# Attention and routed experts on one core: deeper order of expert products, the last routing in pieces, and the first two groups' routing placed first

## The chip, the cores and the metric

The kernel runs on 1 core of one Trainium2 chip. The time is the device time of one execution in microseconds (us). Matrix products run on TensorE (PE in the profile), elementwise work and reductions on VectorE (DVE), activations and copies out of PSUM on ScalarE (ACT), indirect transfers are issued by GpSimd (POOL), plain transfers by SyncE (SP) and by ACT.

## The reference, cut to what matters

There are 64 tiles of 128 tokens of width 128. First comes a cross attention with a residual, then a routed feed-forward with a residual:

```python
x = x + xattn(layernorm(x), ctx)           # 16 heads of 8, 77 keys per tile
h = layernorm(x)
scores = sigmoid(h @ gate_w.T)             # 64 experts in 8 groups of 8
choice = scores + gate_bias
# best 4 groups by the sum of their two best, then the best 8 experts of those
rw = 2.5 * topk_scores / (sum(topk_scores) + 1e-20)
routed = sum_e rw[:, e] * (silu(h @ Wg[e].T) * (h @ Wu[e].T)) @ Wd[e].T   # I = 88
shared = silu(h @ Sg.T) * (h @ Su.T) @ Sd.T
x = x + routed + shared
```

## The kernel before, in words

**Two stages and two streams of indirect transfers.** The 64 tiles stand in 16 groups of 4. The attention stage goes tile by tile through `slot(g, u, ...)`, a software pipeline in which PE, ACT and DVE each have their own list of what they do in slot u of group g. Two groups behind, DVE also does the routing of a group: `route_scores`, `route_groups`, `route_masked`, `route_top` choose the experts, PE counts with them in `ranks` (into PSUM), and `route_pages`, `route_slots` turn the ranks into row numbers, the tile `slots`. As soon as the slots of a group stand, POOL sends the group's normed rows to DRAM, sorted by expert (`routed_rows`): `scatter(g)`, 4 x 8 indirect transfers. After all 16 scatters it fetches the experts' results back, `gather(g)`, again 32 indirect transfers a group, into a ring of 6 buffers (`back_ring`). POOL works strictly in that order: 512 scatters, then 512 gathers.

**The expert stage.** Rows lie in pages of 128 rows, each page of one expert. There are 640 pages, 4 to a step, so 160 steps. The first 448 pages (112 steps) take the rows of the first 12 groups, the other 192 pages those of the last 4. In a step PE transposes four pages (`turn`), multiplies them with gate and up weights (`gate_up`, into the PSUM tile `PG`), transposes the product of the two halves back (into `PH`) and multiplies with the down weights (`down`, into `PY`). ACT does the sigmoid of `PG` (`gate_out`) and the copies `rows_across` (into `b_xt`) and `b_ht`; DVE does `inner` (two multiplications out of `PG` into `b_h`) and `scaled` (`PY` into `ring_y`); SP loads the rows of a step (`load_rows`) and stores its results (`store_rows`). `PG` has one buffer, so `gate_up(j+1)` waits until `inner(j)` is done (semaphore `d_bh`). From step 24 on a group's shared expert goes through too, spread over 8 steps: two pairs of products at places 1 and 4 (`SH_UP`), the down product at place 6, on DVE the pairs of multiplications at places 2 and 5 (`SH_GATE`), the addition at place 7.

**Combining.** `combine(n)` waits on DVE for the 8 gathered rows of tile n, adds them up in three additions (512, 256, 128 wide) and adds the scaled sum to the residual. The list `BACK_STEP` says behind which step it stands on DVE. POOL's gather of tile n+6 needs the buffer of tile n and so waits for that combine (`d_fin`). `gather(g)` waits until 8(g+3) steps have been stored, 8(g+5) from group 12 on.

**What holds the steps back in SP's list.** SP waits for the scatters of 12 groups ahead of step 0, and for the scatters of all 16 groups ahead of the loads of step 24.

## Time and profile before

| | |
|---|---|
| median of 3 runs (lowest to highest) | 1467.84 us (1466.01 to 1468.62) |
| time of the profiled execution | 1468.25 us |
| its span, first to last instruction | 1466.5 us |
| busy: PE, DVE, ACT, POOL | 1195.2, 920.0, 654.1, 989.9 us |
| indirect transfers on POOL | 512 scatters, then 512 gathers |
| PE in 40 slices, tenths | 6989988888888888947888888888888888888800 |
| POOL in 40 slices, tenths | 1017677777777777777756777777777677457775 |
| first transposes of the expert stage on PE | start at 639.75 us |
| `gate_up` starts 72 steps apart | 802.50 and 1137.52 us |
| DMA engines busy, in windows of 40 us from 820 to 1060 us | 0.62 to 0.67 |
| last `down` on PE | starts at 1392.05 us |

A POOL at 7 tenths is one that issues one transfer after the other: each counts as busy for 0.96 us and the next starts 0.30 us later. In the rows below a bracket says how long the engine was idle before the row and what ended it.

### The profile page before, as it was taken

The page shows a single profiled execution, that of the slowest core. Times are in us where ns is not written, and L with a number is a line of the kernel's source. Part 1 is how long each engine was busy: PE and PEld are TensorE (multiplying, and loading weights), DVE is VectorE, ACT ScalarE, POOL GpSimd, SP SyncE. Part 2 cuts the span into 40 slices and gives each one's busy share as a digit, 9 for nine tenths or more (in the row PEclk, how much of TensorE's full clock was granted, in tenths as well). Part 3 has the DMA queues.
Part 4 walks back from the last instruction along what each step waited for, and adds up shares of the span by engine and source line. Part 5 has one row for each costly group of instructions (what it writes and reads, how often), then busy time and mean ns, then how long its engine had stood idle before and what let it go on. Part 6 is the DMA issues. An engine that isn't in the chain of part 4 may idle for free.

```text
span 1466.5 us, 35381 instructions
## 1 busy us (share of the span) xinstructions
PE 1195.2 (82%) x12256; PEld 930.5 (63%) x12257; DVE 920.0 (63%) x2741; ACT 654.1 (45%) x1374; POOL 989.9 (67%) x1045
## 2 busy tenths in 40 slices
PE   6989988888888888947888888888888888888800
PEld 3656666666666665637767777777777777777700
DVE  5467777877877776866434556565655555656621
ACT  5656666666666655422433333333333333333300
POOL 1017677777777777777756777777777677457775
PEclk9999999999999999978999999999999999999955
DMA  9953333333333392134656666666666666556521
GB/s 311 244 137 118 114 122 122 122 122 122 122 121 121 115 287 70 61 103 138 183 158 169 173 181 181 179 179 177 174 173 180 170 171 172 156 155 184 164 74 48
DMA packets 244545, 222.69 MB, mean 152 GB/s; under 512 B 24811, under 2 KB 200288, under 8 KB 244064
## 3 DMA queue, kind: packets, MB, share of 16 engines
q1 hardware_dynamic: 200218, 145.20, 33.5%
q0 software_dynamic: 32768, 67.17, 16.2%
q10 hardware_dynamic: 11430, 8.67, 2.0%
q8 instruction: 72, 1.18, 0.3%
q14 instruction: 57, 0.47, 0.1%
HBM read 95.11 MB, written 125.83 MB: 151 GB/s over the span
## 4 chain that ended last, share of the span: by engine, by line
PE 33%; POOL 28%; DVE 15%; issue 13%; ACT 6%; DVEq 3%; DMA 1%; POOLq 0%; SPq 0%
POOL routed_rows L471 22%; PE banks L1312 11%; DVEq L712 3%; PE banks L1322 3%; PE banks L1332 3%; DVE arena L1046 2%; DVE arena L1044 2%; PE banks L1145 2%; POOL route_space L487 2%; POOL rows_space L487 2%; ACT arena L666 2%; POOL arena L487 2%; ACT arena L660 2%; PE banks L1165 2%; PE banks L1347 2%
## 5 line engine op out<-in xcount | busy, mean ns | idle before, releaser
L471 POOL DMA_INDIRECT routed_rows<-rows_space,slots x512 | 492.9, 963 | 252.5 <-issue 251.3
L1312 PE MATMUL banks<-wall,arena 128*128 x1280 | 240.8, 332 | 42.8 <-issue 25.0
L1044 DVE TENSOR_TENSOR arena<-arena,banks 128x352 f32<-128x352 f32 x160 | 83.2, 520 | 285.2 <-ACT arena L666 282.7
L1312 PEld LDWEIGHTS banks<-wall,arena 128*128 128x128 f32 x1280 | 198.1, 194 | 82.1 <-issue 82.0
L487 POOL DMA_INDIRECT arena<-expert_out,slots x176 | 169.0, 960 | 95.5 <-issue 52.1
L564 ACT ACTIVATE arena<-banks 77x512 f32<-77x512 f32 x256 | 137.9, 588 | 186.3 <-PE banks L1165 173.4
L487 POOL DMA_INDIRECT route_space<-expert_out,slots x176 | 168.6, 958 | 60.4 <-issue 53.6
L660 ACT ACTIVATE arena<-banks 128x512 f32<-128x512 f32 x160 | 95.6, 597 | 218.6 <-PE banks L1303 216.0
L487 POOL DMA_INDIRECT rows_space<-expert_out,slots x160 | 154.6, 966 | 51.4 <-issue 48.1
L1322 PE MATMUL banks<-wall,arena 88*128 x1280 | 172.2, 278 | 1.3 <-ACT arena L675 0.8
L1322 PEld LDWEIGHTS banks<-wall,arena 88*128 88x128 f32 x1280 | 163.0, 193 | 4.7 <-issue 3.8
L666 ACT ACTIVATE arena<-banks 128x356 f32<-128x356 f32 x160 | 74.8, 467 | 182.4 <-PE banks L1312 182.4
L1332 PE MATMUL banks<-ident,arena 128*88 128x128 f32 x640 | 101.8, 282 | 62.3 <-DVE arena L1046 61.8
L772 DVE TENSOR_REDUCE row_min<-banks 128x8 f32<-128x616 f32 x128 | 101.6, 794 | 70.5 <-PE banks L1145 68.5
L1165 PE MATMUL banks<-arena 64*77 64x128 f32 x2048 | 139.7, 276 | 5.4 <-ACT arena L564 5.4
L1165 PEld LDWEIGHTS banks<-arena 64*77 64x77 f32 x2048 | 118.2, 146 | 31.5 <-issue 12.9
L675 ACT ACTIVATE arena<-banks 88x512 f32<-88x512 f32 x160 | 94.4, 590 | 66.7 <-PE banks L1332 63.3
L1332 PEld LDWEIGHTS banks<-ident,arena 128*88 128x88 f32 x640 | 65.7, 124 | 88.3 <-DVE arena L1046 87.6
L1145 PE MATMUL banks<-arena 64*128 64x308 f32 x512 | 103.0, 479 | 12.6 <-DVE row_min L772 12.6
L1054 DVE TENSOR_TENSOR arena<-banks,arena 128x512 f32<-128x512 f32 x160 | 109.3, 683 | 3.5 <-PE banks L1322 2.1
L1303 PE MATMUL banks<-ident,arena 128*128 128x128 f32 x640 | 97.4, 275 | 5.2 <-DMA arena<-routed_rows 5.2
L1303 PEld LDWEIGHTS banks<-ident,arena 128*128 128x128 f32 x640 | 77.1, 142 | 23.5 <-issue 21.4
(171 smaller groups left out, 1803.5 us busy)
## 6 DMA issues: line engine op xcount, KB each, us to landing
routed_rows<-zeros SPq DMA_DIRECT2D x20, 2048.0 KB
arena<-routed_rows SPq DMA_DIRECT2D x160, 256.0 KB
expert_out<-arena SPq DMA_DIRECT2D x160, 256.0 KB
routed_rows<-rows_space,slots POOLq DMA_INDIRECT x512
normed_t<-xn_t ACTq DMA_DIRECT2D x16, 256.0 KB
arena<-normed_t SPq DMA_DIRECT2D x16, 256.0 KB
out<-xres ACTq DMA_DIRECT2D x15, 256.0 KB, 2.5
wall<-in_Wg SPq DMA_DIRECT2D x1, 2816.0 KB
```

The lines of the kernel that those rows point to most:

```text
L471: nc.gpsimd.indirect_dma_start(out=routed_rows, out_offset=bass.IndirectOffsetOnAxis(ap=slots[:, g, u, k:k + 1], axis=0), in_=rows[r][:, u ...
L487: nc.gpsimd.indirect_dma_start(out=back_ring[b][:, k * D:(k + 1) * D], out_offset=None, in_=expert_out[0:steps * G * P, :], in_offset=bass ...
L564: nc.scalar.activation(probs_t[0:SK, i * 512:(i + 1) * 512], T[b][0:SK, :], ACT.Exp, scale=-1.0).then_inc(a_exp, 1)
L660: nc.scalar.activation(b_xt, PX, ACT.Copy).then_inc(a_bx, 1)
L1044: v.tensor_tensor(h_v, b_sig[r][:, :, :, 0:I], PG[:, :, :, 0:I], ALU.mult)
L1054: v.tensor_tensor(ring_y[r], PY.rearrange("p (u d) -> p u d", d=D), sc, ALU.mult).then_inc(d_by, 1)
L1145: last = mm(banks[:, b, 0:QH * SK], q_t[p][rws, h, u * P:(u + 1) * P], k_bd[p][rws, h, u, :, :].rearrange("r j k -> r (j k)"), start=True, ...
L1165: last = mm(T[b][0:SK, j * P:(j + 1) * P], k_bd[p][rws, x, u, j, :], q_t[p][rws, x, u * P:(u + 1) * P], start=True, stop=True)
L1303: last = nc.tensor.transpose(PX[:, u * P:(u + 1) * P], rin[r][:, u, 0:D], ident[:, :])
L1312: last = mm(banks[:, u // 2, (u % 2) * WGU:(u % 2 + 1) * WGU], b_xt[:, u * P:(u + 1) * P], wflat[:, bass.ds(ex[u], WST)][:, 0:WGU], start= ...
L1322: last = mm(PY[:, u * D:(u + 1) * D], b_ht[0:I, u * P:(u + 1) * P], wflat[0:I, bass.ds(ex[u], WST)][:, WGU:WST], start=True, stop=True)
L1332: last = nc.tensor.transpose(PH[0:I, u * P:(u + 1) * P], b_h[:, u * I:(u + 1) * I], ident[:, :])
```

## The change

It has these parts.

1. **Order of the expert products on PE.** The step was `turn(j+1)`, transposes of `b_h` for j, `gate_up(j+1)`, `down(j)`. It becomes `gate_up(j+1)`, `turn(j+2)`, transposes for j, `down(j-1)`. `b_h` and `b_ht` get a second buffer, in tiles that the attention stage has left. ACT and DVE follow: `gate_out(j+1)` ahead of `rows_across(j+2)`, and `scaled(j-1)` behind `inner(j+1)`.
2. **SP's waits.** Steps 24 to 111 no longer wait for the last 4 groups' scatters; that wait stands ahead of step 112. The first loads wait for the last attention scores (`p_st`) and no longer for the last residual (`a_res`).
3. **The last group's routing** is cut into pieces, one behind each of the expert steps 3 to 17. Its slots stand behind step 13 and no longer behind step 3.
4. **Split sums.** `combine` becomes `combine_first` (the 512 wide addition) behind one step and `combine_rest` behind the next; `BACK_STEP` goes from 30 + 2.3(n+1) to 36 + 2.5(n+1), rounded up. Before, 8 tiles are combined behind the last step, now 15.
5. **The first two groups.** `routed_first` puts the whole routing of groups 0 and 1 in one block on DVE; the weights' sum, the normalisation of tile n-2, the statistics and the second half of the minima stand behind it. For group 1 PE's `ranks` is placed early in the slot (`early_rank`).

```diff
-LAST_TOP, LAST_PLACES, LAST_TABLE = 0, 3, 4
-LAST_RANKS = 2
+LAST_ROWS, LAST_NORMED, LAST_LOGITS, LAST_RANKS = 0, 1, 2, 9
+FIRST_STEPS = PORTION_PAGES[0] // G
...
+        b_ht = [b_ht0, xn[:, :]]
+        b_h = [b_h0, xn_t[:, 0:G * I]]
...
-        BACK_STEP = [30 + -(-23 * (n + 1) // 10) for n in range(NT)]
+        BACK_STEP = [36 + -(-25 * (n + 1) // 10) for n in range(NT)]
...
-            sp.wait_ge(a_res, NT)
+            sp.wait_ge(p_st, 2 * NT)
...
             sp.wait_ge(s_norm, 16 * NG)
+            expert_loads(SHARED_FROM)
+            with sp.Fori(SHARED_FROM + 1, FIRST_STEPS // 8) as i:
+                expert_loads(i)
             for r in range(ROWS_RING):
                 sp.wait_ge(s_scat[r], 16 * G * K * NG // ROWS_RING)
-            expert_loads(SHARED_FROM)
-            with sp.Fori(SHARED_FROM + 1, SHARED_FROM + NG) as i:
+            with sp.Fori(FIRST_STEPS // 8, SHARED_FROM + NG) as i:
...
+            def routed_first(g):
+
+                n = G * (g + 2)
+                route_masked(g)
+                route_top(g)
+                least(n, 0)
+                route_pages(g)
+                route_slots(g)
+                attn_norm(n - 2)
+                dve.wait_ge(a_res, n - 2)
+                tile_stats(n - 3, 1)
+                least(n, 1)
+                drain()
+                route_sum(g)
+                token_stats(g + 4)
...
-                scaled(j)
+                if j > 0:
+                    scaled(j - 1)
...
                     if BACK_STEP[n] == j:
-                        combine(n)
+                        combine_first(n)
+                    if BACK_STEP[n] + 1 == j:
+                        combine_rest(n)
...
                     scores(s, u, p, 0)
+                if early_rank is not None:
+                    ranks(early_rank)
                 if three:
                     project(s - 3)
...
-                if more:
-                    turn(j + 1, lap if q % RING < RING - 1 else lap + 1, (q + 1) % RING)
+                if more > 0:
+                    gate_up(j + 1)
+                if more > 1:
+                    turn(j + 2, lap, (q + 2) % RING)
                 pe.wait_ge(d_bh, j + 1)
...
-                if more:
-                    gate_up(j + 1)
-                down(j)
+                if not first:
+                    down(j - 1, (q - 1) % 2)
```

**PE in slot 0 of group 3**, where the routing of group 1 falls due. Before, behind the scores of tile 12 (`arena` 128x308) come the projection of tile 9, the weighted values of tile 10 and the scores across of tile 11:

```order
L1145 MATMUL banks<-arena 128x308 [waits d_sub,a_bd,a_q]
L1145 MATMUL banks<-arena 128x308
L1189 MATMUL banks<-bo_sb,ones_e 128x128 [waits a_res,d_ao]
L1190 MATMUL banks<-xres,ident 128x128
L1191 MATMUL banks<-wo_sb,ao_t 128x128
L1181 MATMUL banks<-arena 32x128 [waits a_min,d_ao,a_exp]
```

In the changed kernel the ranks (out of `chosen`) stand between the scores and the projection:

```order
L1248 MATMUL banks<-arena 128x308 [waits d_sub,a_bd,a_q]
L1248 MATMUL banks<-arena 128x308
L1317 MATMUL banks<-chosen,upper 128x64 [waits a_es,d_chosen]
L1317 MATMUL banks<-chosen,upper 128x64
L1319 MATMUL banks<-chosen,ones_bf 128x64
...
L1322 MATMUL banks<-chosen,ones_bf 128x64 x4
L1292 MATMUL banks<-bo_sb,ones_e 128x128 [waits a_res,d_ao]
L1293 MATMUL banks<-xres,ident 128x128
```

The wait for `d_chosen` moved ahead of the projection and all behind it; before, it stood in the next slot.

**PE in an expert step** of the loops. Before, the transposes of `b_h` (88x128) wait for DVE's `d_bh`, and `gate_up` (128x177) stands behind them:

```order
L1303 MATMUL banks<-ident,arena 128x128 [waits s_rin2]
L1303 MATMUL banks<-ident,arena 128x128 x3
L1332 MATMUL banks<-ident,arena 88x128 [waits d_bh]
L1332 MATMUL banks<-ident,arena 88x128 x3
L308 TENSOR_LOAD tile_exp
L1312 ISA [waits d_bh,a_bx]
L1312 MATMUL banks<-wall,arena 128x177
```

In the changed kernel `gate_up` is the first to wait for `d_bh`; the rows' transposes, the transposes of the step before it and a `down` (88 rows, 128x128) follow:

```order
L1420 ISA [waits d_bh,a_bx]
L1420 MATMUL banks<-wall,arena 128x177
...
L1411 MATMUL banks<-ident,arena 128x128 [waits s_rin1]
L1411 MATMUL banks<-ident,arena 128x128 x3
L1443 MATMUL banks<-ident,xn_t 88x128 [waits a_bht,d_bh]
L1443 MATMUL banks<-ident,xn_t 88x128 x3
L311 TENSOR_LOAD tile_exp
L1430 ISA [waits d_by,a_bht]
L1430 MATMUL banks<-wall,arena 128x128
```

The products that need no result of the current `gate_up` now stand between one `gate_up` and the next.

**DVE in the expert steps**, one combine. Before, its four instructions stand in one place behind `scaled` (128x512 out of PSUM):

```order
L1054 TENSOR_TENSOR arena<-banks,arena 128x512 [waits s_yst0,p_by]
L1062 TENSOR_TENSOR rows_space<-rows_space 128x512 [waits s_back4]
L1062 TENSOR_TENSOR rows_space<-rows_space 128x256
L1062 TENSOR_TENSOR rows_space<-rows_space 128x128
L1065 SCALAR_TENSOR_TENSOR xres<-rows_space,out_scale,xres 128x128
```

In the changed kernel they stand behind two steps:

```order
L1118 TENSOR_TENSOR arena<-banks,arena 128x512 [waits s_yst1,p_by]
L1125 TENSOR_TENSOR rows_space<-rows_space 128x512 [waits s_back4]
L1108 TENSOR_TENSOR arena<-arena,banks 128x352 [waits a_bsig]
L1110 TENSOR_TENSOR arena<-arena,banks 128x352
L1118 TENSOR_TENSOR arena<-banks,arena 128x512 [waits s_yst2,p_by]
L1125 TENSOR_TENSOR rows_space<-rows_space 128x256
L1125 TENSOR_TENSOR rows_space<-rows_space 128x128
L1138 SCALAR_TENSOR_TENSOR xres<-rows_space,out_scale,xres 128x128
```

The two multiplications of the next `inner` (128x352) came between the first addition and the rest.

## Rows read from the trace of the kernel before

**Rows 1.** Timeline of POOL: start us, us, instruction, idle before it.

```profile
102.66 1.14 POOL L471 DMA_INDIRECT routed_rows<-rows_space,slots  x1 [90.48 <-issue]
...
150.17 0.96 POOL L471 DMA_INDIRECT routed_rows<-rows_space,slots  x1 [6.57 <-issue]
...
773.09 0.98 POOL L487 DMA_INDIRECT arena<-expert_out,slots  x1 [15.53 <-DMA expert_out<-arena]
...
1173.75 0.94 POOL L487 DMA_INDIRECT route_space<-expert_out,slots  x1 [5.25 <-DVE xres L1065]
...
1248.22 0.94 POOL L487 DMA_INDIRECT rows_space<-expert_out,slots  x1 [2.97 <-DVE xres L1065]
...
1295.20 0.94 POOL L487 DMA_INDIRECT arena<-expert_out,slots  x1 [26.93 <-DMA expert_out<-arena]
...
1456.14 0.94 POOL L487 DMA_INDIRECT route_space<-expert_out,slots  x1 [0.30 <-issue]
```

**Rows 2.** Timeline of DVE, routing of group 0, and the slots of group 2.

```profile
82.73 1.72 DVE L787 RECIPROCAL route_space<-route_space 128x256 f32<-128x256 f32 x1
...
91.19 0.29 DVE L842 TENSOR_SCALAR chosen<-route_space 128x256 bf16<-128x256 f32 x1
...
95.59 0.22 DVE L859 TENSOR_TENSOR over<-banks,room 128x64 f32<-128x64 f32 x1
...
101.43 0.18 DVE L896 TENSOR_SCALAR slots<-places 128x32 int32<-128x32 f32 x1
...
124.30 0.80 DVE L772 TENSOR_REDUCE row_min<-banks 128x8 f32<-128x616 f32 x1 [2.75 <-PE banks L1145]
...
186.50 0.18 DVE L896 TENSOR_SCALAR slots<-places 128x32 int32<-128x32 f32 x1
```

**Rows 3.** Timeline of PE, slot 0 of group 3.

```profile
127.13 0.48 PE L1189 MATMUL banks<-bo_sb,ones_e 1*128 1x128 f32 x2
...
134.67 0.40 PE L1154 MATMUL banks<-ident,row_min 128*16 128x128 f32 x4
```

**Rows 4.** Busy time by window: PE, PEld, DVE, ACT, POOL, granted clock, DMA, GB/s.

```profile
92.00:94.00 2.00, 1.22 (x13) 0.88 (x12) 1.93 (x3) 0.00 (x0) 0.00 (x0) 0.50 0.89 343
```

**Rows 5.** Timeline of PE, one plain expert step and the start of the next.

```profile
842.67 1.46 PE L1312 MATMUL banks<-wall,arena 128*128 x8 [0.21 <-issue]
843.97 1.06 PE L1322 MATMUL banks<-wall,arena 88*128 x8
844.86 0.60 PE L1303 MATMUL banks<-ident,arena 128*128 128x128 f32 x4
845.84 0.64 PE L1332 MATMUL banks<-ident,arena 128*88 128x128 f32 x4 [0.38 <-DVE arena L1046]
846.64 1.46 PE L1312 MATMUL banks<-wall,arena 128*128 x8 [0.16 <-issue]
```

**Rows 6.** Timeline of PE, products of the shared expert.

```profile
835.49 1.95 PE L1347 MATMUL banks<-sd_w,arena 88*128 88x128 f32 x16
...
848.83 1.02 PE L1341 MATMUL banks<-arena,sg_w 128*88 128x512 f32 x2
...
850.55 0.60 PE L1303 MATMUL banks<-ident,arena 128*128 128x128 f32 x4
850.98 0.60 PE L1332 MATMUL banks<-ident,arena 128*88 128x128 f32 x4
```

**Rows 7.** Timeline of DVE: shared pair, combine; then `inner` and `scaled`.

```profile
832.59 0.67 DVE L1078 TENSOR_TENSOR arena<-arena,banks 88x512 f32<-88x512 f32 x1
...
833.94 1.58 DVE L1062 TENSOR_TENSOR route_space<-route_space 128x512 f32<-128x512 f32 x3
835.60 0.35 DVE L1065 SCALAR_TENSOR_TENSOR xres<-route_space,out_scale,xres 128x128 f32<-128x128 f32 x1
...
844.66 0.52 DVE L1044 TENSOR_TENSOR arena<-arena,banks 128x352 f32<-128x352 f32 x1 [1.70 <-ACT arena L666]
...
845.70 0.68 DVE L1054 TENSOR_TENSOR arena<-banks,arena 128x512 f32<-128x512 f32 x1
```

**Rows 8.** Chain that ended last, 700 to 830 us: start, us, what.

```profile
759.61 3.75 DMA arena<-routed_rows
```

More of the change, by code:

```diff
@@ L955, in slot @@
                 if u == 3:
-                    if stats_of:
+                    if stats_of and g not in (1, 2):
                         token_stats(g + 3)
@@ L1015, in _ @@
             slot(2, 3, 0)
-            group(3, 1)
+            routed_first(1)
+            slot(3, 1, 1, pages_of=None)
+            slot(3, 2, 1)
+            slot(3, 3, 1)
             for i2 in range(2, NG // 2 - 2):
@@ L1025, in _ @@
             slot(NG, 1, 0, new=False)
-            slot(NG, 2, 0, new=False, two=False, tokens=False)
-            route_scores(NG - 1)
-            route_groups(NG - 1)
+            dve.wait_ge(a_res, NT)
+            tile_stats(NT - 1, G - 1)
             def out_scales():
@@ L1054, in scaled, with fold @@
                 v.tensor_tensor(ring_y[r], PY.rearrange("p (u d) -> p u d", d=D), sc, ALU.mult).then_inc(d_by, 1)
[L1056 to L1058 removed]
+            def fold(n, halves):
                 part = back_ring[n % BACK_RING]
[L1060 removed]
+                for half in halves:
                     w = half * D
@@ L1103, in _ @@
                     if BACK_STEP[n] == j:
-                        combine(n)
+                        combine_first(n)
+                    if BACK_STEP[n] + 1 == j:
+                        combine_rest(n)
+            scaled(STEPS - 1)
             for n in range(NT):
                 if BACK_STEP[n] >= STEPS:
-                    combine(n)
+                    combine_first(n)
+                if BACK_STEP[n] + 1 >= STEPS:
+                    combine_rest(n)
         @block.tensor
@@ L1221, in ranks, with slot @@
                 last.then_inc(p_rank, 1)
-            def slot(g, u, i2, p, new=True, one=True, two=True, three=True, nextp=True, route=True, rank=None):
+            def slot(g, u, i2, p, new=True, one=True, two=True, three=True, nextp=True, route=True, rank=None,
+                     early_rank=None):
                 s = G * g + u
@@ L1289, in _ @@
                 slot(2, u, 1, 0)
-            group(3, 1, 1)
+            slot(3, 0, 1, 1, early_rank=1)
+            for u in range(1, G):
+                slot(3, u, 1, 1)
             for i2 in range(2, NG // 2 - 1):
@@ L1314, in gate_up, with down @@
                 last.then_inc(p_bgu, 1)
-            def down(j):
+            def down(j, half):
                 ex = read_four(mybir.EngineType.PE, j * G)
@@ L1352, in _ @@
             pe.wait_ge(s_tab, 16)
-            pe.wait_ge(a_res, NT)
             turn(0, 0, 0)
-            normed2_across(NG - 1)
             gate_up(0)
-            logits(NG - 1)
+            turn(1, 0, 1)
             def expert_steps(i, shared=True, last=False):
                 for q in range(8):
-                    expert_step(8 * i + q, 2 * i + q // RING, q, i - SHARED_FROM if shared else None,
-                                more=not last or q < 7)
+                    expert_step(8 * i + q, 2 * i + (q + 2) // RING, q, i - SHARED_FROM if shared else None,
+                                more=min(2, 7 - q) if last else 2, first=isinstance(i, int) and i == 0 and q == 0)
+                    if isinstance(i, int) and i == 0 and q == LAST_NORMED:
+                        normed2_across(NG - 1)
+                    if isinstance(i, int) and i == 0 and q == LAST_LOGITS:
+                        logits(NG - 1)
                     if isinstance(i, int) and 8 * i + q == LAST_RANKS:
```

140 lines of the change are left out of this document (99 added, 41 removed).

## The prediction

> **What bounds the kernel now.** I read the page's 40 slices first: PE is busy over 80% nearly everywhere, POOL stands at 7 tenths from its first transfer to its last. So I went to POOL's timeline [rows 1]. 480 scatters lie between 150.17 and the end of the last one (773.09 less 15.53 of idle is 757.6): 607.4 us, 1.265 us each. The gathers run from 773.09 to 1456.14; with 34.3 us of idle taken out (below) 648.8 us for 511, 1.270 each. 1024 transfers at that pace are 1298 of the 1466.5 us. The rest is the head up to 102.66, the holes, and the end: 1466.5 - 1456.14 = 10.4 us from the last gather to the last instruction. So POOL sets the time, in each stretch in which nothing keeps it waiting; PE's waits count only where they make a hole in POOL.
>
> The holes, each less the usual 0.30 us between two transfers [rows 1]: 6.3 ahead of group 1; 15.2 ahead of the first gather, which waits for stored results; 4.9 and 2.7, where it waits for a combine; 26.6 at 1295.20, where group 12's gather waits for 136 stored steps. The last four make 49.4 us. Their cause is one: PE's steps stop for the last scatters (they wait for them from step 24 on) and go on at 4.65 us a step (802.50 to 1137.52 for 72 steps).
>
> **The change part by part.**
>
> *SP's waits.* Steps 24 to 111 go on while POOL still scatters. Ahead of the last scatter's end there is time for more than 24 steps (estimate below), so the first gather finds its results: -15.2.
>
> *Order on PE.* A plain step takes 846.64 - 842.67 = 3.97 us now, and PE waits 0.38 us in it for `inner` [rows 5]. PE's own work is 1.30 (`gate_up`) + 0.89 (`down`) [rows 5] + 0.43 (`turn`, where the next product follows it without a wait) [rows 6] + 0.43 for the other transposes, taken as equal: 3.05. The loop through `PG` can't be faster than `gate_up`, sigmoid, `inner`: `inner` starts 844.66 - 842.67 = 1.99 after `gate_up` and PE goes on at 845.84, so 3.17 us [rows 5, 7]. In the new order everything else fits under that loop. I take 3.2; bounds 3.17 and 3.97 (no gain). The shared expert adds 850.55 - 848.83 = 1.72 twice and about 1.8 of the row's 1.95 once in 8 steps [rows 6]: 8 x 3.2 + 5.2 = 30.8.
>
> *Split sums and DVE.* In a new step `scaled(j-1)` starts when `down(j-1)` ends, about 3.25 after `gate_up`, and holds DVE for 0.60 (its 0.68 overlaps the next), until 3.9. The next `inner` can start at 3.2 + 1.99 = 5.2. The window of 1.3 takes a first addition (about 0.7 of the 1.58) or the rest (about 0.9 + 0.3) [rows 7]: no cost in a plain step. Behind a shared pair (833.94 - 832.59 = 1.35) it doesn't fit: DVE is free at 5.25, and a piece delays `inner`, and with it PE, by 0.7 or 1.2. Pieces stand behind 4 steps of 5, so two pairs in 8 steps cost 1.6, the group's addition (0.7) another 0.4. Together 32.8, or 4.1 us a step. (The same count for the order of before gives 8 x 3.97 - 0.8 + 5.2 + 1.1 = 37.3 for 8 steps; 8 x 4.65 = 37.2 is what the trace has.)
>
> *BACK_STEP.* It puts the combine of tile 48 behind the last step, and POOL's tile 54 waits for it, so 10 tiles are left for the time after the last step. With one tile in 2.5 steps, 10.3 us, against 8 x 1.27 = 10.2 us on POOL, neither waits long for the other. Expert work begins some 12 us later than now (below); its first transposes, at 639.75 now, no longer wait the last 3 to 4 us for a load, so they start near 647; I estimate 20 us for the first four steps, which share DVE with the last normalisation, and 3.4 for each of the next 20 with the routing pieces: step 24 near 735, step 160 at 735 + 128 x 4.1 + 8 x 3.2 = 1286. POOL at its own pace is at tile 54 at 767 + 54 x 10.16 = 1316. So there are 25 us to spare, and the holes of 4.9, 2.7 and 26.6 close: -34.2.
>
> *Last routing in pieces.* The slots of group 15 come behind step 13, near 706; POOL wants them at 767 - 40 = 727. Cost nothing. The cover is 20 us; beyond it, each us counts.
>
> *First two groups.* Group 0's block runs 82.73 to 101.6; with 1.2 of statistics ahead, 0.9 of sums and 2.5 of normalisation and minima moved behind, its slots come 4.6 us earlier, and so does the first scatter. That alone is worth nothing: POOL comes to group 2 with its slots late. These stand at 186.7 [rows 2], so that POOL would take them from 188, and they move with PE. Here lies the cost. In slot 0 of group 3 PE goes from 127.13 on with other work [rows 3]; now it stands there in `ranks`, waiting for `chosen`. DVE is through with the minima at 125.1 (124.30 + 0.80) and needs 91.48 - 82.73 = 8.75 for the choice [rows 2]: 133.9, so PE stands for 6.8 us, and the projection, the weighted values and all scores are queued behind. Pages and slots (95.59 to 101.6, 6.0 us [rows 2]), 0.8 and 2.4 us of minima and normalisation follow: the second minima of tile 12 come at 143.1. The product that waits for them stands at 134.67 now [rows 3]: 8.4 later. Group 0's block holds PE 1.3 us longer in the same way. And the idle costs clock: after PE's 2.4 us wait for group 0's `chosen` the granted clock stood at 0.50 (1.2 of 2.4 GHz) for about 6 us [rows 4], half of which is lost, 3 us, and now two such waits lie on PE's path. Against that some 1.4 us of PE waits and moved ranks. Between 8 (no clock lost) and 15 I take 12: slots of group 2 at 198.7, their scatter 1.3 later at 200.0. Now it starts at 150.17 + 32 x 1.265 = 190.6. So POOL is 9.4 us later from there on: +9.4. Bounds: -2.7 (PE catches up, the slots stay at 186.7) and +12.4.
>
> *The sum.* 1466.5 - 15.2 - 34.2 + 9.4 = 1426.5 of span. The profiled execution's own time is 1.75 over its span and 0.4 over the median of the runs: 1427.8, say **1428 us**. By the bounds of the first groups' part alone 1416 to 1431.
>
> **The rivals.**
>
> *POOL isn't slowed at the start.* PE may work off its delay before group 2's slots fall due. For it: DVE's total work is the same. Against: DVE itself waits for PE there (2.75 us at 124.30 [rows 2]), so PE has no reserve. 1416 us.
>
> *Steps bound the end.* If a shared step takes more than 4.3 us (1286 + 25 for the end of step 160), each further 0.1 adds 12.8 us. The load of expert numbers (`tile_exp`) that now stands between the transposes and `down`, or `inner` queued behind more DVE work than counted, could do it: 0.2 more would give 1454.
>
> *The new schedule without the faster step: slower than now.* With 4.65 us a step the last step ends at 735 + 128 x 4.65 + 8 x 3.8 = 1361; the combine of tile 48, 80 gathers of 1.27 and the end of 10.4 follow: 1361 + 5 + 100.3 + 10.4 = 1477 of span, 1478 us. It decides from 4.57 us a step on. For it: the wait that goes is only 0.38 us, and the loop through `PG` stays. Against: the count that gives today's 37.2 gives 32.8.
>
> *Rows come late.* SP's store of a step now waits one step longer (for `scaled(j-1)`), `turn` comes one step earlier, and SP's list holds the load behind the store and, at each eighth step, behind the wait for the shared pair. There the load is issued about 0.8 us into a step and its `turn` comes 3.2 + 1.3 + 0 to 1.2 later, 4.5 to 5.7. A landing takes 3.75 [rows 8]: just in time. Twice as long would cost about 3 us in 8 steps, 0.37 a step: 4.47 against the 4.3 from which steps bound the end, and 0.17 x 128 = 22, 1450 us. For it: the DMA engines are already 62 to 67% busy in the expert stage. Against: that is no full queue, and PE waits for no load between 802 and 1137. The Trainium skill (DMA: Bandwidth & Descriptors, section "Issuing engines are not separate DMA queues") says that transfers started by SP, ACT and POOL run on the same 16 DMA engines and interleave. By that rule loads get slower as steps and indirect transfers move closer together, which speaks against this change; no row of before shows them so close.
>
> **How the numbers follow.** The forecast has 0.62, POOL not slowed 0.12, steps bound the end (1434 to 1466) 0.12, late rows 0.06, slower than now 0.06; 0.02 is left for no change. Its own range is 1420 to 1433; 8 in 10, with the second case and the lower half of the third and fourth, is 1413 to 1454. A difference of 0.2%, 3 us, is about what a measurement of this kernel can tell. Faster 0.90, same 0.03, slower 0.07.
>
> **What would show it.** Right: no hole over 2 us in POOL between 205 and the last gather; a first gather some 1.3 us behind the last scatter, near 767; PE standing 6 to 7 us ahead of `ranks` near 135; about 33 us for 8 steps; `gate_up` no longer behind DVE for more than 0.2 us in a plain step. Wrong: POOL waiting for `xres` of a combine over and over (steps too slow), PE waiting for loaded rows, a hole ahead of group 15's scatters, or group 2's slots at 187.

## The result, and the profile after

The changed kernel takes 1429.14 us (median of 4 runs, 1426.27 to 1431.02) against 1466.92 for the kernel before: a ratio of 0.974 (95% interval 0.9718 to 0.9762). The forecast was 1428. The profiled execution has a span of 1424.5 us.

POOL's timeline of the changed kernel (start us, us, instruction, idle before it and what ended it) answers to [rows 1]:

```profile
97.95 1.14 POOL L476 DMA_INDIRECT routed_rows<-rows_space,slots  x1 [85.72 <-DMA routed_rows<-zeros]
...
146.79 0.96 POOL L476 DMA_INDIRECT routed_rows<-rows_space,slots  x1 [8.07 <-issue]
...
200.13 0.96 POOL L476 DMA_INDIRECT routed_rows<-rows_space,slots  x1 [12.77 <-DVE slots L943]
...
766.03 0.95 POOL L476 DMA_INDIRECT routed_rows<-rows_space,slots  x1 [0.30 <-issue]
767.29 0.98 POOL L492 DMA_INDIRECT arena<-expert_out,slots  x1 [0.30 <-issue]
...
1414.16 0.94 POOL L492 DMA_INDIRECT route_space<-expert_out,slots  x1 [0.30 <-issue]
```

From 200.13 on there is no hole left. The four holes of before (15.2, 4.9, 2.7 and 26.6) are gone. Group 1 still waits for its slots, and now group 2 does too, so that POOL is at group 2 9.5 us later than before (190.6). The forecast of the span was 1426.5, and its three terms are all there: -15.2, -34.2, +9.5. The measured span is 2 us below it, and 1.9 of these are two more holes of before that the prediction didn't list (POOL, before):

```profile
1097.81 0.94 POOL L487 DMA_INDIRECT route_space<-expert_out,slots  x1 [1.27 <-DMA expert_out<-arena]
...
1226.44 0.94 POOL L487 DMA_INDIRECT route_space<-expert_out,slots  x1 [1.18 <-issue]
```

With these taken out too a gather took 1.266 us before, not the prediction's 1.270, and it takes the same now: (1414.16 - 767.29) / 511 = 1.266. DVE's slots of groups 0 and 2 ([rows 2]: 101.43 and 186.50) stand at

```profile
96.72 0.18 DVE L943 TENSOR_SCALAR slots<-places 128x32 int32<-128x32 f32 x1
...
199.04 0.18 DVE L943 TENSOR_SCALAR slots<-places 128x32 int32<-128x32 f32 x1
```

the first 4.7 us earlier, the second 12.5 later.

PE in plain expert steps, which answers to [rows 5]:

```profile
711.37 1.46 PE L1420 MATMUL banks<-wall,arena 128*128 x8
712.67 0.60 PE L1411 MATMUL banks<-ident,arena 128*128 128x128 f32 x4
713.10 0.60 PE L1443 MATMUL banks<-ident,arena 128*88 128x128 f32 x4
713.54 1.06 PE L1430 MATMUL banks<-wall,xn 88*128 x8
714.73 1.46 PE L1420 MATMUL banks<-wall,arena 128*128 x8
```

No row has a bracket, so PE waits for no other engine in a plain step. The step takes 3.36 us (714.73 - 711.37) where it took 3.97. From `down` to the next `gate_up` it is 1.19 us, of which `down` itself needs 0.89 (as in [rows 5]); 0.30 goes by without a wait that the profile names. Steps with the shared expert, by DVE's `scaled` 15 x 8 steps apart, and the last `scaled` of all:

```profile
787.24 0.69 DVE L1118 TENSOR_TENSOR arena<-banks,arena 128x512 f32<-128x512 f32 x1
...
1264.85 0.69 DVE L1118 TENSOR_TENSOR arena<-banks,arena 128x512 f32<-128x512 f32 x1 [0.15 <-PE banks L1430]
...
1285.75 0.69 DVE L1118 TENSOR_TENSOR arena<-banks,arena 128x512 f32<-128x512 f32 x1 [0.84 <-PE banks L1430]
```

(1264.85 - 787.24) / 15 = 31.8 us for 8 steps, against 37.2. PE does wait once for loaded rows, which no term of the sum had (PE's timeline; then the busy time by window, with the granted clock, as in [rows 4]):

```profile
728.21 1.46 PE L1420 MATMUL banks<-wall,arena 128*128 x8 [0.17 <-issue]
...
731.57 1.46 PE L1420 MATMUL banks<-wall,arena 128*128 x8
741.40 1.12 PE L1411 MATMUL banks<-ident,arena 128*128 128x128 f32 x4 [8.36 <-DMA arena<-routed_rows]
...
744.87 2.57 PE L1420 MATMUL banks<-wall,arena 128*128 x8
```

```profile
741.00:747.00 6.00, 5.60 (x24) 5.54 (x25) 0.69 (x1) 1.19 (x2) 4.56 (x5) 0.50 0.75 236
747.00:753.00 6.00, 5.87 (x44) 5.55 (x43) 3.17 (x6) 3.06 (x6) 4.70 (x5) 0.93 0.69 189
```

The `gate_up` behind the one at 731.57 is that of step 24. It would have come at 731.57 + 3.36 = 734.9 and comes at 744.87, and the one behind it comes at 749.33 and not at 738.3: 8.36 us of waiting and 6 us at a granted clock of 0.50 cost 11 us together. The transposes at 741.40 wait for the first load of step 24. SP's queue shows what stands ahead of it:

```profile
725.44 0.39 SPq L395 DMA_DIRECT2D expert_out<-arena  x1
726.08 0.37 SPq L373 DMA_DIRECT2D page_words<-t_exp_i  x1
737.08 0.26 SPq L376 DMA_DIRECT2D tile_exp<-page_words  x1
737.39 0.37 SPq L383 DMA_DIRECT2D arena<-normed_t  x1
737.80 0.43 SPq L389 DMA_DIRECT2D arena<-routed_rows  x1
```

SP writes the second table of expert numbers (`page_words`), waits 11 us for it to land, reads it back, and only then loads rows. Yet POOL has no hole behind it: the 11 us cost nothing.

Early on, in slot 0 of group 3 ([rows 3] before), PE of the changed kernel stands ahead of the ranks. Its product of tile 12's second minima (`row_min`) comes 13.8 us later than before (134.67). It has no bracket: PE comes to it without a wait, busy until then with what was queued behind the ranks, while DVE had ended those minima at 146.87 + 0.78 = 147.65 (PE, then DVE):

```profile
130.55 0.79 PE L1248 MATMUL banks<-arena 64*128 64x308 f32 x4
138.17 0.29 PE L1317 MATMUL banks<-chosen,upper 128*128 128x64 bf16 x2 [6.83 <-DVE chosen L875]
...
148.48 0.40 PE L1257 MATMUL banks<-ident,row_min 128*16 128x128 f32 x4
```

```profile
146.87 0.78 DVE L781 TENSOR_REDUCE row_min<-banks 128x8 f32<-128x616 f32 x1
```

### The profile page after: what moved, and what is told of

Same layout as the page of the kernel before. It is cut to its first block, busy times and chain, and to the rows that moved or that the text cites. A ratio compares the mean times of both kernels' runs of the same rounds, so it can differ in the third digit from the quotient of the medians.

```text
span 1424.5 us, 35497 instructions
## 1 busy us (share of the span) xinstructions
PE 1157.3 (81%) x12256; PEld 940.3 (66%) x12257; DVE 928.6 (65%) x2741; ACT 640.2 (45%) x1376; POOL 989.9 (69%) x1045
## 4 chain that ended last, share of the span: by engine, by line
PE 45%; DVE 20%; POOL 13%; issue 9%; ACT 5%; DVEq 5%; DMA 2%; another core or an unknown queue 0%; SPq 0%; POOLq 0%
PE banks L1420 10%; PE banks L1430 7%; DVEq L721 5%; POOL rows_space L492 4%; POOL arena L492 4%; POOL route_space L492 4%; PE banks L1248 4%; PE banks L1411 3%; PE banks L1443 3%; PE banks L1268 3%; PE banks L1284 3%; DVE row_min L781 3%; PE banks L1228 2%; ACT arena L542 2%; ACT rows_space L583 2%
## 5 line engine op out<-in xcount | busy, mean ns | idle before, releaser
L1420 PE MATMUL banks<-wall,arena 128*128 x1280 | 232.0, 324 | 32.9 <-DVE arena L1110 16.2
L1108 DVE TENSOR_TENSOR arena<-arena,banks 128x352 f32<-128x352 f32 x80 | 41.7, 521 | 91.1 <-ACT arena L671 90.1
L1411 PEld LDWEIGHTS banks<-ident,arena 128*128 128x128 f32 x640 | 80.3, 142 | 11.2 <-DMA arena<-routed_rows 9.6
L1430 PE MATMUL banks<-wall,xn 88*128 x640 | 85.6, 277 | 1.0 <-DVE arena L1118 1.0
L1430 PE MATMUL banks<-wall,arena 88*128 x640 | 84.6, 275 | 0.2 <-issue 0.2
L1108 DVE TENSOR_TENSOR xn_t<-arena,banks 128x352 f32<-128x352 f32 x80 | 41.6, 520 | 63.3 <-ACT arena L671 61.9
L1430 PEld LDWEIGHTS banks<-wall,xn 88*128 88x128 f32 x640 | 78.6, 193 | 1.4 <-issue 1.4
L1430 PEld LDWEIGHTS banks<-wall,arena 88*128 88x128 f32 x640 | 77.8, 192 | 0.4 <-issue 0.4
```

The lines of the kernel that those rows point to most:

```text
L1108: v.tensor_tensor(h_v, b_sig[r][:, :, :, 0:I], PG[:, :, :, 0:I], ALU.mult)
L1411: last = nc.tensor.transpose(PX[:, u * P:(u + 1) * P], rin[r][:, u, 0:D], ident[:, :])
L1420: last = mm(banks[:, u // 2, (u % 2) * WGU:(u % 2 + 1) * WGU], b_xt[:, u * P:(u + 1) * P], wflat[:, bass.ds(ex[u], WST)][:, 0:WGU], start= ...
L1430: last = mm(PY[:, u * D:(u + 1) * D], b_ht[half][0:I, u * P:(u + 1) * P], wflat[0:I, bass.ds(ex[u], WST)][:, WGU:WST], start=True, stop=True)
```

## The experiments

The theory to test was the prediction's: POOL sets the time; the step order and the moved wait close its holes; the block for the first two groups costs it 9.4 us because PE stands in `ranks`. Spans below are those of the profiled executions.

**1. Start of before.** The changed kernel without part 5.

```diff
...
-            routed_first(0)
+            route_masked(0)
+            route_top(0)
+            route_sum(0)
+            slot(2, 0, 0, top_of=None)
+            route_pages(0)
+            route_slots(0)
...
-            routed_first(1)
...
+            group(3, 1)
...
-            slot(3, 0, 1, 1, early_rank=1)
...
+            group(3, 1, 1)
```

> The changed kernel with DVE and PE order of the first two groups as before (no block, no early ranks); all else stays. Theory (POOL sets the time from group 2's scatters on, and the block made these late): first scatter near 102.7, group 2's first scatter back from 200.1 to about 190.6, last scatter near 756.5, first gather 1.3 behind it, every later transfer 9.5 us earlier: span about 1415 against 1424.5. Rival (POOL isn't slowed at the start, the 9.5 us are lost again at a later wait, such as the first gather's for stored results or group 15's slots): group 2 earlier, but span 1422 to 1426.

1418.13 us, ratio 0.9672 (0.965 to 0.9694), span 1415.6. POOL in it:

```profile
150.69 0.95 POOL L476 DMA_INDIRECT routed_rows<-rows_space,slots  x1 [6.59 <-issue]
```

Group 2's first scatter stands at 191.13 without a hole, the first gather at 758.63. The theory holds: part 5 makes POOL 9 us later (200.13 against 191.13), and the 9 us reach the end whole (spans of 1424.5 and 1415.6; the medians lie 11 apart). This version beats both kernels.

**2. Ranks late.** Only PE's ranks of group 1 go back to their usual place within the slot, behind the projection (still one slot earlier than in the kernel before).

```diff
-            slot(3, 0, 1, 1, early_rank=1)
+            slot(3, 0, 1, 1, rank=1)
```

> The changed kernel with PE's ranks of group 1 in their usual place of the same slot, behind the projection, the weighted values and the first scores across, so that PE doesn't stand 6.8 us ahead of this work. Theory of the prediction (PE's standing delays what is queued behind it): group 2's first scatter 5 to 7 us earlier, 193 to 195, span about 1418. Rival (the second minima of tile 12 come late because DVE's own list puts them behind pages and slots, and PE's next product waits for these minima either way): group 2's first scatter stays within 1.5 us of 200.1, span 1423 to 1426, and PE stands about as long, behind row_min and no longer behind chosen.

1430.78 us, ratio 0.9761 (0.9739 to 0.9782), span 1427.3; group 2's first scatter at 201.73, not earlier but 1.6 us later. PE, now not held ahead of the projection, waits further on:

```profile
138.02 0.23 PE L1317 MATMUL banks<-chosen,upper 128*128 128x64 bf16 x2 [2.27 <-DVE chosen L875]
...
147.32 0.61 PE L1257 MATMUL banks<-ident,row_min 128*16 128x128 f32 x4 [4.25 <-DVE row_min L781]
```

The rival holds for this edit: PE stands about as long as before, 2.27 + 4.25 instead of 6.83, and at the end it stands for DVE's second minima of tile 12, which end at 147.3 here. In the changed kernel they ended at 147.65 and PE itself came at 148.48. So two paths end there less than 1 us apart, PE's standing with the work behind it and DVE's list, and taking the first away leaves the second. Clock goes with the extra 1.6 us: behind its wait PE ran at a granted clock of 0.50 from 147 to 152, where the changed kernel has 1.00.

**3. Sums and statistics behind.** Minima and normalisation go back ahead of pages and slots, and PE's ranks to their old place; only `route_sum` and `token_stats` stay behind the slots.

```diff
-            routed_first(0)
+            route_masked(0)
+            route_top(0)
+            slot(2, 0, 0, top_of=None)
+            route_pages(0)
+            route_slots(0)
+            route_sum(0)
+            token_stats(4)
...
-            routed_first(1)
-            slot(3, 1, 1, pages_of=None)
+            slot(3, 0, 1, top_of=None)
+            route_masked(1)
+            route_top(1)
+            slot(3, 1, 1)
+            route_sum(1)
+            token_stats(5)
...
-            slot(3, 0, 1, 1, early_rank=1)
...
+            group(3, 1, 1)
```

> The changed kernel with the first two groups partly as before: the minima and the normalisation ahead of pages and slots again, PE's ranks in their old place, but the weights' sums and the statistics of groups 4 and 5 still behind the slots. Theory (with the minima in time nothing holds PE, and what is left of the hole ahead of group 1 is shorter by the 2.1 us of sum and statistics that moved behind): group 1's first scatter near 148.6 against 150.7 with the start of before, group 2's near 189, span 1413 to 1414 (the start of before gave 1415.6). Rival (DVE waits for PE at these places anyway, so that an earlier slot is not to be had by moving DVE's own work): group 1's first scatter at 150 to 151, span 1415 to 1417.

1417.32 us, ratio 0.9654 (0.963 to 0.9678), not to be told from experiment 1 by this measurement; span 1418.8. Group 2 follows without a hole, as there. Group 1's scatter came at 152.62, neither at 148.6 nor at 150.7: both views were wrong. The first scatter was 2.7 us earlier (100.53), but the 2 us of sum and statistics now stand ahead of the next minima, and PE waits for those:

```profile
102.26 0.79 PE L1258 MATMUL banks<-arena 64*128 64x308 f32 x4 [2.20 <-DVE row_min L781]
```

The granted clock was 0.66 from 100 to 110 us, where it was 1.00 in experiment 1. Here an order of DVE's own work that delays PE gave nothing back.

**4. The wait moved, alone.** The kernel before, with SP's wait for the last scatters at step 112.

```diff
             sp.wait_ge(s_norm, 16 * NG)
+            expert_loads(SHARED_FROM)
+            with sp.Fori(SHARED_FROM + 1, PORTION_PAGES[0] // G // 8) as i:
+                expert_loads(i)
             for r in range(ROWS_RING):
                 sp.wait_ge(s_scat[r], 16 * G * K * NG // ROWS_RING)
-            expert_loads(SHARED_FROM)
-            with sp.Fori(SHARED_FROM + 1, SHARED_FROM + NG) as i:
+            with sp.Fori(PORTION_PAGES[0] // G // 8, SHARED_FROM + NG) as i:
```

> The kernel before with one part of the change alone: SP's wait for the last scatters moved from step 24 to step 112. Theory of the prediction (the hole of 15.2 ahead of the first gather is that wait's): the first gather comes near 759, 14 us earlier, span some 1452. Rival (at the same place SP also waits about 10.6 us for the table of expert numbers to be written before it may read it; the wait for scatters ended only some 2 us after that): the first gather moves from 773 to about 771, span 1462 to 1466.

1464.43 us, ratio 0.9975 (0.9959 to 0.9991): a gain of 3 us, as the rival had it. Even these are not shown to be the wait's: the first gather comes 4.0 us earlier than before, but so does the first `scaled` (659.97 instead of 664.20), which stands ahead of the edit.

```profile
769.09 0.98 POOL L489 DMA_INDIRECT arena<-expert_out,slots  x1 [11.73 <-DMA expert_out<-arena]
...
1291.51 0.94 POOL L489 DMA_INDIRECT arena<-expert_out,slots  x1 [26.68 <-DMA expert_out<-arena]
```

**5. The wait moved, and the table written by ACT.** Is it the table that holds SP? The kernel of experiment 4, with the second write on ACT's queue behind step 5; SP keeps the read.

```diff
+                if j == 5:
+                    act.wait_ge(d_tab, 2)
+                    act.wait_ge(s_tab, 16)
+                    act.dma_start(page_words.rearrange("c p -> p c"), t_exp_i[:, :], allow_slow_non_contiguous=True
+                                  ).then_inc(s_tabw, 16)
...
```

> The kernel before with SP's wait for the last scatters moved to step 112, and the second write of the table issued by ACT behind step 5. Theory (what held SP, and with it the stores of steps 19 to 23 and all later steps, was the table's write of 10.6 us, with the wait for scatters ending at nearly the same time): the first gather comes near 761, the steps 10 to 12 us earlier than with the wait moved alone, and since steps set the end here the span is 1451 to 1455. Rival (rows are late there for another reason, such as the shared expert's start at step 24): first gather near 769 and span 1461 to 1465, as with the wait moved alone.

1464.22 us, ratio 0.9971 (0.9952 to 0.9991), the first gather at 772.37. The table's write is gone from SP's list, and nothing is won: my explanation by the table falls. In both kernels the result of step 24 comes 109 us after that of step 0 (769.1 - 660.0 in experiment 4, 772.4 - 663.7 here), as in the kernel before (773.0 - 664.2). So neither the wait for scatters nor the table held these steps up. At 4.5 us a step 24 of them are not done sooner, and PE waits for no rows at step 24 in either kernel.

**6. The step order, alone.** The kernel before with the new order on PE, ACT and DVE and the second buffers; all waits, the routing, sums and `BACK_STEP` of before.

```diff
-                    turn(j + 1, lap if q % RING < RING - 1 else lap + 1, (q + 1) % RING)
+                    gate_up(j + 1)
+                if more > 1:
+                    turn(j + 2, lap, (q + 2) % RING)
...
-                    gate_up(j + 1)
-                down(j)
+                if not first:
+                    down(j - 1, (q - 1) % 2)
...
-                scaled(j)
+                if j > 0:
+                    scaled(j - 1)
```

> The kernel before with the new order of the expert step alone (PE, ACT, DVE, the second buffers); its waits, its last routing, its sums and BACK_STEP stay. Theory (the step order alone lifts the steps from 4.65 to about 4.1 us, so that they no longer hold POOL behind the first gather): first gather near 771, no hole for combines or for group 12's stored steps, span about 1432 to 1435. Rival (without the deeper BACK_STEP and the split sums, combines that wait for gathers hold the steps, and POOL again waits for stored steps of group 12): span 1445 to 1460, a hole of over 10 us near 1280.

1437.66 us, ratio 0.9799 (0.978 to 0.9818). Some 30 us for this part alone, and no hole behind the first gather, as the theory said: with the sums in one piece and the `BACK_STEP` of before, steps still run ahead of POOL. But the first gather came later than in either kernel:

```profile
777.28 0.98 POOL L489 DMA_INDIRECT arena<-expert_out,slots  x1 [19.53 <-DMA expert_out<-arena]
```

PE stood 14.01 us for the rows of step 24, with SP at the wait for scatters until 759.11. Faster steps only reach that wait sooner.

**7. The wait put back.** The changed kernel with SP's wait for all scatters ahead of step 24.

```diff
             sp.wait_ge(s_norm, 16 * NG)
+            for r in range(ROWS_RING):
+                sp.wait_ge(s_scat[r], 16 * G * K * NG // ROWS_RING)
             expert_loads(SHARED_FROM)
```

> The changed kernel with SP's wait for all scatters put back ahead of step 24's loads. Theory (with the faster steps SP reaches that wait 30 us before the last scatter lands, so it is this wait that would hold the stores of steps 19 to 23): SP goes on near 768, the first gather comes some 18 us later, near 785, as in the kernel with the step order alone, nothing is caught up, and the span is 1441 to 1448. Rival, from the kernel before with the wait moved alone, which gained 3 us (the wait hardly counts beside the 10.6 us for the table's writing, in this kernel too): first gather within 4 us of 767, span 1424 to 1429.

1449.58 us, ratio 0.9886 (0.9861 to 0.9912), span 1445.7.

```profile
786.72 0.98 POOL L494 DMA_INDIRECT arena<-expert_out,slots  x1 [20.08 <-DMA expert_out<-arena]
```

The theory holds: 20 us here, at most 3 in experiment 4, for the same wait.

**8. The step of before.** The changed kernel with the old order on PE, ACT and DVE (the diff of experiment 6 backwards).

> The changed kernel with the old order of the expert step on PE, ACT and DVE; the moved waits, the last routing in pieces, the split sums and the deeper BACK_STEP stay. The prediction's rival says slower than before: with some 4.65 us a step POOL's tile 54 waits for the combine of tile 48, which stands behind the last step, and 80 gathers follow it. By the trace of the changed kernel step 24 ends near 763 with the old order, the last step near 1395, the end near 1510 (1478 by the prediction's own step 24). The other view (the deeper BACK_STEP costs nothing, since a combine that is due late only moves work): span 1450 to 1470.

1493.58 us, ratio 1.018 (1.0152 to 1.0207): slower than before. The first gather has no hole (769.49, the last scatter at 768.23), but POOL waits again and again for combines, now and then for stored results, 67 us in all, the first time here:

```profile
838.45 0.94 POOL L492 DMA_INDIRECT arena<-expert_out,slots  x1 [9.30 <-DVE xres L1137]
```

The last `scaled` stands at 1375.8. With the prediction's own formula for this rival (5 + 100.3 + 10.4 behind the last step) that makes 1491.5; the span is 1493.0. The match is closer than the formula deserves: it has tile 54 wait for the last combines, and POOL's last wait is for tile 50, at 1342.35. My 1395 for the last step was too late, the prediction's 1361 too early.

**9. The last routing whole.** The changed kernel with scores and choice behind step 3, ranks behind 4, pages and slots behind 5, the rest behind 6.

```diff
-LAST_ROWS, LAST_NORMED, LAST_LOGITS, LAST_RANKS = 0, 1, 2, 9
+LAST_ROWS, LAST_NORMED, LAST_LOGITS, LAST_RANKS = 0, 1, 2, 4
...
                 if j == 3:
-                    route_inverse(NG - 1)
...
+                    route_scores(NG - 1)
+                    route_groups(NG - 1)
+                    route_masked(NG - 1)
+                    route_top(NG - 1)
+                if j == 5:
+                    route_pages(NG - 1)
+                    route_slots(NG - 1)
```

> The changed kernel with the last group's routing in large pieces again: scores and choice behind step 3, pages and slots behind step 5, table, sum and scales behind step 6, ranks behind step 4. Theory (the pieces only keep steps from stalling; POOL has reserve both ways): PE waits 10 to 14 us in the first eight steps, slots of group 15 stand near 692 instead of 706.6, all later steps come 10 to 14 us later, the first gather still 1.3 us behind the last scatter (the store of step 23 near 758), span 1424 to 1428. Rival (those 12 us are more than POOL's reserve, some 9 us at the combines of the first tiles): a hole of 2 to 5 us at a gather near 830 and span 1428 to 1432.

1438.38 us, ratio 0.9797 (0.9779 to 0.9815), span 1439.9: slower than both expectations. PE waits for the choice, and the first gather for results:

```profile
686.60 0.29 PE L1300 MATMUL banks<-chosen,upper 128*128 128x64 bf16 x2 [5.88 <-DVE chosen L875]
```

```profile
779.59 0.98 POOL L492 DMA_INDIRECT arena<-expert_out,slots  x1 [8.52 <-DMA expert_out<-arena]
```

From the result of step 0 to that of step 8 it takes 45 us instead of 29: in this pair of executions the pieces save 16, more than the 10 to 14 expected. Another 7 us of delay stand ahead of the edit (the first `scaled` comes at 669.0, not 661.9), and this execution is the slowest of its four; how much of the 9 us between the medians is the edit's stays open.

**10. The table read later.** The changed kernel with the read of the second table one block of 8 steps after its write.

```diff
+            def read_table(n, first, last):
...
             expert_loads(SHARED_FROM)
+            read_table(1, PORTION_PAGES[0], PAGES)
             with sp.Fori(SHARED_FROM + 1, FIRST_STEPS // 8) as i:
```

> The changed kernel with the second read of the table of expert numbers issued 8 steps later, so that SP doesn't hold the loads of step 24 until the table's write has landed. Theory (POOL sets the time, PE's steps have reserve): PE's wait of 8.4 us for rows near 741 goes, later steps come 10 to 13 us earlier (the last scaled result near 1274 and not 1286), and the span stays within 2 us of 1424.5. Rival (the steps still set part of the end, so that a wait removed on PE counts): span 1412 to 1418.

1427.39 us, ratio 0.9726 (0.97 to 0.9751): as the changed kernel. But PE still waits, 7.00 us at 750.00. SP no longer waits for the write to land; its next loads are held all the same:

```profile
742.59 6.60 SPq L392 DMA_DIRECT2D arena<-routed_rows  x1
```

The third row load behind that write took 6.60 us to issue, where such a load takes 0.4 to 0.7 elsewhere in this stretch. (The last `scaled` is no earlier, 1296.2, as this execution began its first step 10 us later, ahead of the edit. From the first `scaled` to that of step 24 it takes 92.7 us against 94.1.)

**11. The table written by ACT.** The changed kernel with the second write on ACT's queue behind step 16 (the diff of experiment 5, with 16 for 5).

> The changed kernel with the second write of the table of expert numbers issued by ACT behind step 16, and no longer by SP ahead of step 24. Reading the table later had left a wait of 7.0 us, with the loads behind the write in SP's queue. Theory (the row loads of step 24 stand behind the write in SP's own queue): PE's wait for rows at steps 24 and 25 falls below 1 us, 24 steps take some 85 us from the first scaled result to that of step 24 instead of 94, and the span stays within 2 us of 1424.5, because POOL sets it. Rival 1 (the write holds the DMA engines for every queue): PE waits 4 to 8 us for rows soon after step 16. Rival 2 (steps still count for the end): span 1412 to 1418.

1427.48 us, ratio 0.973 (0.9712 to 0.9748), span 1424.6.

```profile
726.29 0.66 PE L1416 MATMUL banks<-ident,arena 128*128 128x128 f32 x4 [3.32 <-DMA arena<-routed_rows]
```

The wait shrinks from 8.36 to 3.32 and stands earlier, 13 us behind ACT's write: so the larger part went with SP's own queue. For the rest, the profile has the DMA engines at least as busy behind the write as ahead of it, at an eighth of the bytes (busy time by window, as in [rows 4]):

```profile
706.00:712.00 6.00, 5.64 (x44) 5.26 (x42) 5.18 (x15) 2.75 (x6) 4.75 (x5) 1.00 0.82 228
720.00:724.00 4.00, 2.45 (x17) 1.99 (x16) 0.80 (x2) 1.19 (x2) 3.09 (x4) 1.00 1.02 29
```

That the write slows the row loads of another queue fits this, between the theory and the first rival; no run takes it apart further. The Trainium skill (DMA: Bandwidth & Descriptors, section "Issuing engines are not separate DMA queues") has all transfers share 16 engines whoever starts them; the 3.32 us left agree. The last `scaled` came 4 us earlier (1281.66), and the span didn't move: steps don't count for the end by that much.

**12. Seven gathers.** How far can POOL be shortened before the steps bind?

```diff
-                    for k in range(K):
+                    for k in range(K - 1):
...
-                dve.wait_ge(s_back[n % BACK_RING], 16 * K * (n // BACK_RING + 1))
+                dve.wait_ge(s_back[n % BACK_RING], 16 * (K - 1) * (n // BACK_RING + 1))
```

> The changed kernel with 7 instead of 8 gathers for each tile (the eighth choice of each token is left out, its part of the ring is summed as it stands), so 64 gathers fewer. If POOL alone set the time to the end, the span would fall by 64 x 1.25 = 80 us to 1344. Theory (the steps stand close behind POOL: the combines of the first tiles come about 10 us ahead of need, that of tile 48 some 21 us): POOL takes 8.9 us a tile until it meets the combines at 9.93 us a tile, waits for each from some ten tiles on, and ends 10 tiles of 8.9 us behind the last step: 1287 + 89 + 10 = some 1388. Rival (more reserve than the trace shows, since steps speed up with fewer transfers in the queues): 1344 to 1375.

1395.73 us, ratio 0.9497 (0.9464 to 0.953), span 1395.3: 29 us of the 80 come through. From tile 6 on POOL waits for combines, and now and then for stored results:

```profile
821.14 0.94 POOL L492 DMA_INDIRECT arena<-expert_out,slots  x1 [1.32 <-DVE xres L1138]
...
843.53 0.96 POOL L492 DMA_INDIRECT route_space<-expert_out,slots  x1 [3.90 <-DMA expert_out<-arena]
```

The theory holds (1388 expected; this execution's first `scaled` came 3.7 us late): POOL and the steps are close to balance, with POOL as the bound by a little.

## Why the prediction came out right, and where it didn't

- **POOL sets the time.** Right, and shown from both sides: 9 us taken from its start come off the end whole (experiment 1), 4 us taken from the steps give nothing (11), and an eighth off its gathers leaves the steps as the bound (12).
- **-15.2 by SP's waits.** The size was right, the cause was not. The step that failed is the heading under which it was booked: "ahead of the last scatter's end there is time for more than 24 steps" was no matter of SP's waits alone. In the kernel before, 24 steps take 109 us with that wait or without it, and the moved wait leaves 11.4 of the 15.2 (experiment 4), or 13.7 with the table out of SP's way too (5). The step order alone makes 19.2 of it (6). Taken back singly in the changed kernel, the wait's move opens 19.8 (7), the pieces of the last routing 8.2 (9), and the step order nothing (8), where 24 steps take 99.8 us and POOL is 12 us later than before. So the hole needed the moved wait and shorter first steps together.
- **-34.2 by faster steps.** Right; the step order carries it: alone it closes these holes (6), and without it POOL waits 67 us (8). Its terms were off and cancelled. A plain step is 3.36 us, not 3.2: PE's own work is 3.05 and 0.30 passes between `down` and `gate_up`; the loop through `PG` isn't the bound. The 0.30 is gone where shared products stand in that place, so a pair of them adds (757.48 - 754.87) - 1.19 = 1.42 and not 1.72 (rows below). DVE's delays were 2.0 of the 32.8 in eight steps; PE waited 16.9 us for DVE in all from 787 to 1285, about 1.1 in eight. The foreseen kind is there, 0.78 behind a shared pair and a first addition (last rows below, of DVE as in [rows 7], and of PE). The sum is 31.8 where 32.8 was forecast. Step 24 would have stood at 734.9, as forecast (735), but the table cost 11 us; 16 x 1.0 outweigh them, the last eight steps and what follows them take some 5 more than counted, and the last `scaled` stands at 1285.75 (1286 forecast). That these came out even is luck.

```profile
754.87 1.06 PE L1430 MATMUL banks<-wall,arena 88*128 x8
755.76 1.02 PE L1452 MATMUL banks<-arena,sg_w 128*88 128x512 f32 x2
...
757.48 1.36 PE L1420 MATMUL banks<-wall,arena 128*128 x8
```

```profile
920.93 0.71 DVE L1125 TENSOR_TENSOR rows_space<-rows_space 128x512 f32<-128x512 f32 x1
921.71 0.52 DVE L1108 TENSOR_TENSOR arena<-arena,banks 128x352 f32<-128x352 f32 x1
```

```profile
923.08 1.46 PE L1420 MATMUL banks<-wall,arena 128*128 x8 [0.78 <-DVE arena L1110]
```

- **+9.4 by the first two groups.** The size is right to 0.1 us (200.13), the wait of 6.8 at `ranks` too (6.83). But the prediction had PE's standing, and the work queued behind it, as where "the cost lies", and that is half of it. DVE's list, with the second minima behind pages and slots, ends at the same place less than 1 us earlier, and experiment 2, which takes the standing away, wins nothing. The prediction has these minima, at 143.1 and with a product 8.4 us late; they ended at 147.65, with a product 13.8 late. Most of the difference is group 0's block: it shifts DVE by 4.1 us (the minima that start at 128.44 stood at 124.30), not some 1.3. With both paths put back group 2 has no hole (experiments 1 and 3); the minima alone were not tried.
- **Last routing in pieces: "cost nothing".** Right for the slots of group 15 (706.6, forecast 706). What it was worth was left out: with the routing in large pieces the kernel takes 9 us more, not all of which is shown to be the edit's (experiment 9).
- **The pace of the gathers.** The prediction read 1.270 us a gather; it is 1.266, and the rest were two small holes, 1.9 us together. They closed with the others, and no term of the sum had them: the forecast of the span is 2 us too long.
- **The rivals.** "Slower without the faster step" is shown (8), at 1493 instead of 1478. "Rows come late" came true once, behind the table's write and not by the order of loads and stores, and cost nothing. "POOL isn't slowed at the start" was wrong for the change, and is what experiment 1 makes of it.
- **Open.** The split sums and the deeper `BACK_STEP` were not tried apart; experiment 6 ran without them and without a hole behind its first gather, so the late holes close without them. That SP's first loads wait for `p_st` and no longer for `a_res` was not tried apart either.

## What to carry to other kernels

Where one engine issues back to back to the end, price each part of a change by the holes that it opens or closes in that engine's timeline, and undo the parts one by one: here the whole gained 38 us while one of its parts cost 9 to 11. A hole can have several causes, and it closes when the last of them is gone: the same wait was worth at most 3 us with slow steps and 20 with fast ones. Work put ahead on one engine is paid for by what it pushes behind: look for everyone who waits for that, not only for where the wait is first seen.

## What the runs showed of the hardware that had not been expected

- A write of 2.5 KB out of 128 partitions with its order turned (`page_words`) took 11 us from 726.08 to the read behind it at 737.08, which waits for it to land. In experiment 10, where SP doesn't wait, the third row load behind such a write in the same queue took 6.60 us to issue.
- A wait of 2.2 us on PE was followed by a granted clock of 0.66 over 10 us (experiment 3), one of 8.36 by 6 us at 0.50, which is 1.2 of 2.4 GHz.
- POOL's pace didn't change with what else moved: 1.266 us a scatter from 200.13 to 766.03 with the DMA engines 0.44 busy, and 1.266 a gather with them 0.70 busy (756 to 1284 us), as in the kernel before, where they were 0.62 to 0.67 busy.
- The expert stage began at up to 10 us different times in profiled executions whose code is the same up to there (first `scaled` at 661.9 and 671.9). ACT waited there, near 565 to 571 us, 4.06 and 8.10 us for something that the profile doesn't name, behind a stretch in which the DMA engines were over nine tenths busy. The cause stays open.
